# The end of an attention and feed-forward kernel: the last block's softmaxes gathered ahead of its feed-forward, and its output products cut in two

## The diff under test

The finale is built anew. The last four value products of block 15 (`DEFER`, two chunks) leave the attention steps of block 14 and go into the finale. All eight half-chunks' softmaxes come first, with the output products left from block 14, the means, half-chunks 0 to 3's `av` and the attention parts of chunks 0 and 1's output products; these four half-chunks now are the ones that turn on TensorE. The feed-forward follows, with the `av` of half-chunks 4 to 7 (turned by DMA) and the attention parts of chunks 2 and 3 inside it (`END_AT`: at which of the 35 groups). Behind it only the feed-forward parts are left: eight products of two matmuls, each added on VectorE to what is already in the residual tile, and then stored. Buffers in `wv` move elsewhere, since `wv` is in use longer. Removed lines of VectorE's and ScalarE's order are left out here.

```diff
+RING_FFN = (0, 1, 2, 3, 4)
 S_EVEN, S_ODD, TB, AVB = 3, 4, 5, 6
 S_BANKS = ((3, 4), (5, 7))
-END_AV = (10, 15, 20, 25)
-END_VM, END_S, END_S2 = 4, 28, 29
+END_AT = {11: "av4", 14: "av5", 15: "oa20", 18: "oa21", 19: "av6", 22: "av7", 24: "oa30", 27: "oa31"}
+DEFER = (4, 5, 6, 7)
...
+            def project_attn(i, cc, half):
+
+                key = ("oa", i, cc, half)
+                out = free_for(pe, key)
+                at = attn[cc % 2]
+                if half == 0:
+                    pe.wait_ge(*read_of(("av", 8 * i + 2 * cc)))
+                    pe.wait_ge(*read_of(("av", 8 * i + 2 * cc + 1)))
+                for ec in range(8):
                     mm = pe.matmul(out[:], at[:, ec * 128:(ec + 1) * 128],
                                    wo[:, (half * 8 + ec) * 512:(half * 8 + ec + 1) * 512],
-                                   start=False, stop=(ec == 7))
+                                   start=(ec == 0), stop=(ec == 7))
+                mm.then_inc(full_of(key)[0], 1)
+
+            def project_rank(i, cc, half):
+
+                key = ("o", i, cc, half)
+                out = free_for(pe, key)
+                if cc == 0 and half == 0:
+                    for rc in range(2):
+                        pe.wait_ge(*read_of(("q2", i, rc)))
+                for rc in range(2):
+                    mm = pe.matmul(out[:], Q_fm[:, rc * 512 + cc * 128:rc * 512 + cc * 128 + 128],
+                                   V2[:, (half * 2 + rc) * 512:(half * 2 + rc + 1) * 512],
+                                   start=(rc == 0), stop=(rc == 1))
                 mm.then_inc(full_of(key)[0], 1)
 
...
                 n = 8 * i
                 scores(n)
+                value(i, 4)
                 scores(n + 1)
                 project_out(i - 1, 2, 0)
-                project_out(i - 1, 2, 1)
+                value(i, 5)
+                scores2(n)
                 av(n - 2)
                 scores(n + 2)
+                scores2(n + 1)
+                project_out(i - 1, 2, 1)
+                value(i, 6)
                 scores(n + 3)
-                for s in range(4):
-                    scores2(n + s)
+                scores2(n + 2)
                 av(n - 1)
+                value(i, 7)
+                turn_end(n)
+                scores(n + 4)
+                scores2(n + 3)
+                value_means(i)
                 project_out(i - 1, 3, 0)
+                turn_end(n + 1)
+                scores(n + 5)
+                av(n)
+                scores2(n + 4)
                 project_out(i - 1, 3, 1)
+                turn_end(n + 2)
+                av(n + 1)
+                scores(n + 6)
+                scores2(n + 5)
+                project_attn(i, 0, 0)
+                project_attn(i, 0, 1)
+                av(n + 2)
+                scores(n + 7)
+                scores2(n + 6)
+                scores2(n + 7)
+                turn_end(n + 3)
+                av(n + 3)
+                project_attn(i, 1, 0)
+                project_attn(i, 1, 1)
                 for rc in range(2):
                     pe.wait_ge(*read_of(("p", i, rc)))
                 for g in range(32 + LAG):
@@ -848,38 +897,14 @@
                         hidden(i, g)
                     if g >= LAG:
                         second_rank(i, g - LAG)
-                    if g == END_VM:
-                        value_means(i)
-                    if g in END_AV:
-                        av(n + END_AV.index(g))
-                    if g == END_S:
-                        scores(n + 4)
-                    if g == END_S2:
-                        scores2(n + 4)
-                scores(n + 5)
-                scores2(n + 5)
-                project_out(i, 0, 0)
-                scores(n + 6)
-                scores2(n + 6)
-                project_out(i, 0, 1)
-                scores(n + 7)
-                turn_end(n + 4)
-                project_out(i, 1, 0)
-                scores2(n + 7)
-                av(n + 4)
-                turn_end(n + 5)
-                project_out(i, 1, 1)
-                turn_end(n + 6)
-                av(n + 5)
-                project_out(i, 2, 0)
-                av(n + 6)
-                turn_end(n + 7)
-                project_out(i, 2, 1)
-                project_last_begin(i, 0)
-                project_last_begin(i, 1)
-                av(n + 7)
-                project_last_end(i, 0)
-                project_last_end(i, 1)
+                    at = END_AT.get(g, "")
+                    if at[0:2] == "av":
+                        av(n + int(at[2]))
+                    elif at:
+                        project_attn(i, int(at[2]), int(at[3]))
+                for cc in range(4):
+                    project_rank(i, cc, 0)
+                    project_rank(i, cc, 1)
 
...
-                    value(i + 1, s)
+                    if i + 2 < nsc or s not in DEFER:
+                        value(i + 1, s)
...
+            def oa_out(i, cc, half):
+                u = 4 * i + cc
+                b = bank[("oa", i, cc, half)][0]
+                ve.wait_ge(*full_of(("oa", i, cc, half)))
+                ve.wait_ge(p_res, u + 1)
+                st = st_tile(u)[:, half * 512:half * 512 + 512]
+                ve.tensor_tensor(st, B[b][:], st, ALU.add).then_inc(read[b], 1)
+
+            def o_last(i, cc, half):
+
+                b = bank[("o", i, cc, half)][0]
+                ve.wait_ge(*full_of(("o", i, cc, half)))
+                ve.wait_ge(*read_of(("oa", i, cc, half)))
+                st = st_tile(4 * i + cc)[:, half * 512:half * 512 + 512]
                 ve.tensor_tensor(st, B[b][:], st, ALU.add).then_inc(read[b], 1)
...
             i, n = nsc - 1, last
             maxima(n)
+            blocks(n - 1)
             maxima(n + 1)
+            inverse(n)
             after_own(k_sums(i, 6, 8))
             k_table(i)
+            o_out(i - 1, 2, 0)
+            shift2(n)
+            maxima(n + 2)
+            inverse(n + 1)
+            shift2(n + 1)
+            inverse2(n)
+            o_out(i - 1, 2, 1)
             maxima(n + 3)
+            shift2(n + 2)
+            inverse(n + 2)
+            inverse2(n + 1)
+            turn_out(n)
+            maxima(n + 4)
+            vm_add(i)
+            shift2(n + 3)
             o_out(i - 1, 3, 0)
+            inverse2(n + 2)
+            turn_out(n + 1)
+            inverse(n + 3)
+            maxima(n + 5)
+            shift2(n + 4)
             o_out(i - 1, 3, 1)
+            inverse2(n + 3)
+            turn_out(n + 2)
+            maxima(n + 6)
             shift2(n + 5)
+            oa_out(i, 0, 0)
+            oa_out(i, 0, 1)
+            maxima(n + 7)
+            shift2(n + 6)
+            turn_out(n + 3)
+            shift2(n + 7)
             inverse(n + 4)
             inverse2(n + 4)
+            oa_out(i, 1, 0)
+            oa_out(i, 1, 1)
             inverse(n + 5)
             inverse2(n + 5)
+            blocks(n + 4)
             inverse(n + 6)
             inverse2(n + 6)
+            blocks(n + 5)
             inverse(n + 7)
             inverse2(n + 7)
+            blocks(n + 6)
+            av_out(n + 4)
+            blocks(n + 7)
+            av_out(n + 5)
+            oa_out(i, 2, 0)
+            oa_out(i, 2, 1)
+            av_out(n + 6)
+            av_out(n + 7)
+            oa_out(i, 3, 0)
+            oa_out(i, 3, 1)
+            q_out(i, 0)
+            for cc in range(4):
+                o_last(i, cc, 0)
+                o_last(i, cc, 1)
...
+            i, n = nsc - 1, last
+            exponentials(n, 0)
+            v_out(i, 4)
+            exponentials(n, 1)
+            exponentials(n + 1, 0)
+            exponentials(n + 1, 1)
+            v_out(i, 5)
+            av_out(n - 2)
+            exponentials2(n)
+            exponentials(n + 2, 0)
+            exponentials(n + 2, 1)
+            exponentials2(n + 1)
+            v_out(i, 6)
+            exponentials(n + 3, 0)
+            av_out(n - 1)
+            v_out(i, 7)
+            exponentials(n + 3, 1)
+            turn_out(n)
+            exponentials2(n + 2)
+            exponentials(n + 4, 0)
...
+            turn_out(n + 2)
+            av_out(n + 1)
+            exponentials(n + 6, 0)
+            exponentials(n + 6, 1)
+            exponentials2(n + 5)
+            av_out(n + 2)
+            exponentials(n + 7, 0)
+            exponentials(n + 7, 1)
+            turn_out(n + 3)
+            exponentials2(n + 6)
+            av_out(n + 3)
+            exponentials2(n + 7)
+            gelu(i)
+            q_out(i, 1)
...
             load_res(4 * nsc - 5)
-            turn_begin(last - 1)
-            turn_end(last - 1)
+            turn(last - 1)
             store(4 * nsc - 7)
             load_res(4 * nsc - 1)
             load_res(4 * nsc - 4)
             store(4 * nsc - 6)
+            load_res(4 * nsc - 3)
             store(4 * nsc - 5)
-            turn(last)
-            turn(last + 1)
-            turn(last + 2)
```

(188 more changed lines are left out.)

62 lines of the change are left out of this document (12 added, 50 removed).

## The program it belongs to

```python
xn = layernorm(x)                                  # [8, 8192, 1024]
q, k, v = (xn @ w.T + b for each of three)         # 16 heads of 64
# chunks of 128 rows: C = 64 of them
s_intra = q @ k.T / 8 within the chunk;  intra = softmax(s_intra) @ v
k_means, v_means = means of k and v over each chunk
s_inter = q @ k_means.T / 8, only chunks j <= c;  inter = softmax(s_inter) @ v_means
attention = (intra + inter) @ wo.T + bo
ffn = (gelu((xn @ U1) @ V1 + b1) @ U2) @ V2 + b2   # 1024 -> 256 -> 4096 -> 256 -> 1024
out = x + attention + ffn
```

## The kernel as it stood

| | before |
|---|---|
| time, median of 3 runs (lowest to highest) | 1674.02 us (1670.53 to 1674.49) |
| span of the profiled execution, slowest core | 1679.5 us |
| spans of the eight cores | 1667.8 to 1679.5 us |
| PE, DVE, ACT, POOL busy | 97%, 62%, 65%, 29% |
| mean granted TensorE clock, slowest core | 0.996 |
| DMA, mean over the span | 146 GB/s |

### Profiler output for the unedited kernel

One profiled execution on the slowest core, in us unless ns is written; L12 is line 12 of the kernel. 1 busy time (PEld: TensorE's weight loads), 2 busy tenths in 40 slices (PEclk: granted clock), 3 DMA queues, 4 the chain that ended last, 5 costly groups with the idle time before them and its releaser, 6 DMA issues.

```text
span 1679.5 us, 34946 instructions; the slowest of 8 cores (1667.8 to 1679.5 us)
## 1 busy us (share of the span) xinstructions
PE 1629.9 (97%) x10032; PEld 771.5 (46%) x10032; DVE 1047.7 (62%) x1794; ACT 1099.9 (65%) x3266; POOL 479.7 (29%) x346
## 2 busy tenths in 40 slices
PE   6999999999999999999999999999999999999887
PEld 3444444444444444444444444444444444444433
DVE  3377465565756567475675756668575785856845
ACT  5446575766667666576776767666576775757655
POOL 3023141322314223051321414223051331413334
PEclk9999999999999999999999999999999999999989
DMA  9975546355573646646445562544635445462451
GB/s 176 194 180 160 148 132 194 97 149 145 139 199 90 184 117 146 173 114 174 127 148 144 144 209 80 182 120 145 179 111 183 119 146 148 129 199 73 125 143 63
DMA packets 133334, 244.61 MB, mean 146 GB/s; under 512 B 17568, under 2 KB 81056, under 8 KB 130336
## 3 DMA queue, kind: packets, MB, share of 16 engines
q1 hardware_dynamic: 129984, 226.65, 47.5%
q0 software_dynamic: 3168, 15.73, 5.4%
HBM read 158.95 MB, written 96.99 MB: 152 GB/s over the span
## 4 chain that ended last, share of the span: by engine, by line
PE 85%; DMA 4%; ACT 4%; issue 3%; DVE 3%; SPq 1%; DVEq 0%; POOL 0%; another core or an unknown queue 0%; ACTq 0%; POOLq 0%
PE B L623 22%; PE B L793 13%; PE B L726 13%; PE B L806 13%; PE B L635 10%; PE B L733 3%; PE B L709 3%; PE B L667 2%; ACT Ex L1302 2%; PE B L702 2%; PE B L597 2%; DMA AT<-scr 1%; PE B L684 1%; DVE negm L1058 1%; SPq L436 1%
## 5 line engine op out<-in xcount | busy, mean ns | idle before, releaser
L547 POOL TENSOR_TENSOR Ex<-Ex,rz 128x1024 bf16<-128x1024 bf16 x124 | 235.2, 1897 | 926.5 <-DVE rz L1094 926.5
L1269 ACT ACTIVATE H_rot<-B,small 128x512 bf16<-128x512 f32 x512 | 348.4, 688 | 216.5 <-PE B L793 215.9
L1302 ACT ACTIVATE Ex<-B,negm 128x128 bf16<-128x128 f32 x992 | 352.9, 381 | 75.2 <-DVE negm L1058 74.4
L793 PE MATMUL B<-P_fm,V 128*128 128x512 bf16 x1024 | 300.0, 380 | 2.4 <-DVE P_fm L1013 1.2
L806 PE MATMUL B<-H_rot,U 128*128 128x512 bf16 x1024 | 296.7, 379 | 0.0
L726 PE MATMUL B<-wo,attn 128*128 128x512 bf16 x1008 | 240.4, 382 | 3.0 <-ACT attn L1319 1.1
L1118 DVE TENSOR_TENSOR out_st<-B,out_st 128x512 f32<-128x512 f32 x126 | 87.0, 691 | 245.5 <-PE B L733 245.5
L635 PE MATMUL B<-wv,xn_fm 128*128 128x512 bf16 x960 | 226.8, 379 | 0.0
L623 PE MATMUL B<-xn_fm,wq 128*128 128x512 bf16 x960 | 219.3, 379 | 2.3 <-ACT q_fm L1276 2.0
L1302 ACT ACTIVATION_READ_ACCUMULATOR Ex<-B,negm 128x1 f32 x992 | 217.7, 219 | 0.0
L623 PE MATMUL B<-xn_fm,wk 128*128 128x512 bf16 x960 | 216.9, 379 | 0.0
(11 more groups left out here) (127 smaller groups left out, 1736.3 us busy)
## 6 DMA issues: line engine op xcount, KB each, us to landing
scr<-TT SPq DMA_DIRECT2D x120, 384.0 KB, 2.7
AT<-scr SPq DMA_DIRECT2D x480, 96.0 KB, 2.3
out_st<-L_attn_hidden_states SPq DMA_DIRECT2D x63, 512.0 KB, 5.6
out<-out_st SPq DMA_DIRECT2D x63, 512.0 KB, 3.8
x_ring<-L_attn_hidden_states SPq DMA_DIRECT2D x224, 128.0 KB, 5.5
scr_x<-xn_bl SPq DMA_DIRECT2D x14, 1024.0 KB, 6.4
xn_fm<-scr_x SPq DMA_DIRECT2D x56, 256.0 KB, 5.6
U<-L_ffn_U POOLq DMA_DIRECT2D x5, 512.0 KB, 17.8
```

What stands on the lines that cost most here:

```text
L547: gp.tensor_tensor(e, e, rz1[:, small_of(n)].unsqueeze(2) .to_broadcast([128, 8, 128]), ALU.mult).then_inc(p_norm, 1)
L793: mm = pe.matmul(out[:], V1[:, (g * 2 + rc) * 128:(g * 2 + rc + 1) * 128], P_fm[:, rc * 512:(rc + 1) * 512], start=(rc == 0), stop=(rc == 1))
L1269: ac.activation(h_of(g), B[b][:], AF.Gelu_apprx_tanh, bias=b1_f[:, g:g + 1]).then_inc(read[b], 1)
L1302: ex = ac.activation(ex_of(n)[:, (4 * r + p) * 128:(4 * r + p + 1) * 128], B[b][:, p * 128:(p + 1) * 128], AF.Exp, bias=negm[:, o + p:o + ...
```

## A guess before measuring

TensorE was taken to bound the kernel nearly everywhere but at its end. Losses of 11 + 8 + 2, 21 us, against 26 us to win left about 5 or 6 us won: 1668.5 us, range 1661 to 1678.

## Timing with the edit

The edit hardly moved the run time (+0.33%).

| | before | after |
|---|---|---|
| time, median of 12 runs | 1673.12 us | 1678.62 us |
| ratio after to before, 95% interval | | 1.0033 [1.0024, 1.0042] |
| span of the profiled execution, slowest core | 1679.5 us | 1675.4 us |

The kernel is slower by 0.33%, 5.5 us. Some executions (two of the 12 after) fell in a slower state, with one die at a lower clock; the ratios, and the times given for the experiments, leave these out. The two profiled spans stand the other way round: a span also holds what its execution happened to lose ahead of the change. The last low-rank product in block 14's attention begins at 1538.45 us in the profile of before on core 0 and at 1539.19 on the same core after, but at 1546.27 on core 2, the core of the rows of before.

A forecast was written before the change was run, and what follows sets the result against it.

The forecast's parts named there:

- What could be won: Last three stretches before: 21.2 us of TensorE idle and about 5 us by the clock, some 26 us in all.
- The softmax part: Softmaxes ahead of the feed-forward: about 34 us TensorE work, 38 us ScalarE, VectorE about as much; 11 us TensorE idle.
- the strongest way to the other side: Softmax part: gaps halve the clock for most of it, VectorE's order adds waits; 12 us more, 1680 us; slower: 0.17.
- The end: Behind the feed-forward: late additions and four tiles stored at once, 11 to 12 us, 3.5 of it product work; 8 lost.
- The dense feed-forward: Feed-forward placed last, dense on TensorE, so waits between the late softmaxes go; 2 us allowed for stalls inside it.
- The moved values: Attention steps ahead, four values shorter by 7 us: VectorE, busy 34.5 us of 40, can't take them much faster.

## Looking back

### Why the prediction was wrong

Forecast were 1668.5 us, 5 or 6 us faster; measured were 1678.62 us against 1673.12, 5.5 us slower, and outside the range.

**The main cause.** The waits between softmaxes and TensorE were moved ahead of the feed-forward, not removed, and the end behind the last matmul grew. Take as the kernel's last part what follows from the last low-rank product of block 14's attention on. In the medians of eight cores TensorE was idle 16.2 us of it up to the last matmul, 16.5 before; behind the last matmul it took 6.8 us, 3.75 before. The order of the work within the engines' lists made those waits. With only that order changed (chunk 0's output matmuls behind the last scores and chunk 1's inside the feed-forward, the key means' table and one turn earlier on VectorE, the other insertions in the feed-forward later), the kernel took 1673.4 us, against 1683.4 for the change and 1676.0 for before on the same chip, and TensorE's idle time fell to 10.6 us.

**What could be won.** The prediction took 26 us as lost before, read from core 2: 21.2 idle, the end included, and about 5 by the clock. In the medians it was 16.5 idle and 3.75 at the end, and some 4 us of half clock, an estimate: 112.2 us busy against the 108.2 that the same matmuls took at full clock when the waits were filled. That is 24 us. Core 2 was the slowest core and its last part the longest of the eight, 133.2 us against a median of 132.0.

**The softmax part: the step that failed.** For eight softmaxes ahead of the feed-forward the prediction set 34 us of matmuls against 38 us of ScalarE's work and about as much of VectorE's, and put 11 us of TensorE idle there, some 45 us in all, with nothing for the clock. The sums for ScalarE and VectorE were right, 37.8 and 41.1 us; the length was not. The part took 56.3 us on core 0, 14.0 of it idle and about 4.4 more at the half clock: 18 us lost, not 11. With 8 us at the end and 1 in the feed-forward that is 27 us, where the forecast had 21. The sum of an engine's work is the length of a stretch only if it never waits, and here all three waited for one another. TensorE stood 3.8 us for the key means' table, 2.1 us for a PSUM bank that VectorE frees behind the last scores' work, and held back the last scores itself behind 5.3 us of output matmuls. With the output products of two chunks moved the kernel's ratio to before was 1.0016, not 1.0033, with the table earlier 1.0019; these were other series, and the profiles show 1.9 and 1.6 us less. The two together, with the turn earlier and the later insertions, gave 0.9982 and 8.2 us less, more than the sum. The likely reason: with the products alone moved TensorE ran into 3.2 to 3.8 us of new waits for the turned half-chunks' transfers, on every core, and in the joint order into none.

**The clock.** As the strongest way to the other side the prediction had named gaps that bring the clock to half, plus VectorE's order, for 1680 us; it came within 1.4 us of the time. The order was the larger part, TensorE's as well as VectorE's. The clock did fall: after the 3.8 us wait for the table, and again in the last 20 us ahead of the feed-forward, where it stood at 0.74 of full and 16 output matmuls took 5.3 us, not 3.6, a part of them at the lower level, 1.2 GHz. With the waits filled by spare matmuls the clock stayed at 2.4 GHz on core 0 and 4.4 us of matmul time came back in the median, but 2.9 us of it went into longer waits, a part of them for transfers inside the feed-forward. The last part came out 0.4 us shorter, and the ratio was 1.0022. The Trainium skill, TensorE: Matmul & The Clock Gate, section Part 1: The HAM clock gate (the "warmup" mystery), says that the gate follows how busy TensorE has lately been, half clock being the state after idleness; the trace agrees.

**The end.** Forecast were 11 to 12 us behind the feed-forward, 8 of them lost; measured were 11.3, 8 of them beside 3.5 us of products. The term had the right size, in part by luck: the stores were put at some 250 GB/s and 8 us at once, but they went one by one behind the additions, 8.5 us from the first one's issue to the end, and moved about 390 GB/s behind the last matmul. The dense feed-forward came as forecast, 38.6 us with 1 us idle on core 0, where 2 had been allowed. Leaving out the last part of three tiles cut the end to 5.9 us and the ratio to 1.0010. So the late additions and stores make up 3.05 of the 3.4 us that the profiles show as lost, and the waits of the softmax part are why no gain stood against them.

**The moved values.** The prediction held that VectorE, busy 34.5 us of 40 in the last attention steps, left no room to run them faster, so that taking values out would bring little. The reason was misread: those 40 us reach 17 us into the finale, and in the attention steps alone VectorE was busy 28.2 us of 36.7 on that core. The effect came all the same. TensorE did run the steps 7 us shorter (29.7 us busy of 29.7), but the time came back as waits in the softmax part: with the values put back, VectorE's table of key means was ready only 1 us later (read 43.1 against 42.1 us into the last part), and the ratio was 1.0033 against 1.0037.

**What stays open.** The profiles account for 3.4 us of the 5.5 on their stretch (4.3 us, 136.3 against 132.0, when the changed kernel was profiled a second time, at a ratio of 1.0037). Each is one execution, and the time is the slowest of eight cores. But that isn't all of it: in that second series the median core, too, took 5.3 us longer than before in the mean of the runs, and the slowest another 1.2. Where the other 1 to 2 us arise wasn't found.

### What to carry to other kernels

When waits are to be hidden by putting dense work last, count the waits of the new first part by walking its lists engine by engine; the largest sum of busy time is only a lower bound, and here it was 14 us too low (42.3 us of TensorE in a part of 56.3). Before moving a large block, move what is cheap: which product stands ahead of the last scores, and when a small table is built, were worth 10 us of 1680 together with the places that depended on them. Look also at what waits for a transfer behind the place that you make faster: here such waits took back over half of what moving the output matmuls alone had won. And work cut off to be added at the very end, with all stores behind it, has little left to hide it: leaving it out for three tiles of four saved 4.5 us of the last part, 2.6 of them matmuls.

### What the runs showed of the hardware

A small VectorE operation took ten times its usual time beside a GpSimd one. It is the second of the two that build the key means' table, for which TensorE waits at the start of the last block's softmaxes; core 0 of after (duration min, median, max in ns):

```profile
L1066 DVE TENSOR_SCALAR km_bd<-ksum x16: 178/178/1843, 86.6 to 1579.0; 64x32 bf16<-64x32 f32 x16
```

VectorE and GpSimd in order of time on that core:

```profile
1578.92 1.90 POOL L563 TENSOR_TENSOR Ex<-Ex,rz 128x1024 bf16<-128x1024 bf16 x1
...
1579.01 1.84 DVE L1066 TENSOR_SCALAR km_bd<-ksum 64x32 bf16<-64x32 f32 x1
```

It started 0.09 us behind GpSimd's normalisation (1578.92) and ended with it, at 1580.85 and 1580.82. The operation ahead of it, the table's first, took 0.34 us and not 0.17, and it too ended with what GpSimd was at, 1578.99 and 1578.97. On each of the other seven cores the second operation also took 1.83 to 1.85 us. In before, where GpSimd was idle at that moment on core 0, all 16 took 0.18 us, and so did all 16 with the table built earlier. The Trainium skill, SBUF — State Buffer, section Who interferes with whom, says that a VectorE operation in a two-port mode, which `tensor_scalar` can enter, and a GpSimd operation take a shared pair of ports as an exclusive lock, and the one that comes second waits out the other's whole instruction. The trace agrees. It was 1.7 us of TensorE's 3.8 us wait for the table.
